# Decoder layers two and three per half of the nodes, and the first half's attention on VectorE

### Which function is being tuned?

```python
d = gelu(h @ d0_w + d0_b)
d = gelu(d @ d1_w + d1_b)          # second layer, 1024 x 1024
d = d @ d2_w + d2_b                # third layer, 1024 x 256
x = layernorm(x + layernorm(h + d, ln2_g, ln2_b))
Q, K, V = ((x @ W).reshape(N, 8, 32) for W in (Wq, Wk, Wv))
score = softmax(einsum('nhd,ngd->nhg', Q, K) / sqrt(32))
x1 = einsum('nhg,ngd->nhd', score, V).reshape(N, 256)
msg = x1[dst] * x1[src]
attn_out = segment_sum(msg, dst)
```

### What was edited?

The second layer's 512-column products become two halves of 256 columns, each followed by its half of the third layer; its split weights now stay in memory whole. The norms go chunk by chunk. Chunks 0 and 1 are turned and projected between matmuls of the second half's second layer, and their scores and outputs are both multiplied and summed on VectorE, with no identity matmuls. Of the late half, chunk 2 (`ADDED`) has its sums on TensorE and chunk 3 on VectorE. GpSimd takes over the sums of the GRU weights and biases. The weights of the output projection and the feed-forward part are loaded after the second half's second layer.

```diff
 # sync engine
             sp.wait_ge(d1_done, KD)
             for dst, src in ((wqk, wqk_d), (wv, wv_d)):
                 ...
+            sp.wait_ge(d1_done, 2 * KD)
             for dst, src in ((wo, wo_d), (f1_w, f1_d), (f2_w, f2_d)):
 # GpSimd
+            pool.wait_ge(gru_loaded, 32)
+            ih, hh = (x[:, :, 0:2 * H] for x in (w_ih, w_hh))
+            pool.tensor_tensor(ih, ih, hh, ALU.add).then_inc(rz_weights, 1)
             pool.wait_ge(rows_loaded, 16)
             for i, (norm_bias, bias) in enumerate((("ln1_b", "d2_b"), ("t_ln1_b", "f2_b"))):
-                pool.tensor_tensor(bias_sum[:, i], row(norm_bias), row(bias), ALU.add).then_inc(bias_sums, 2)
+                pool.tensor_tensor(bias_sum[:, i], row(norm_bias), row(bias), ALU.add).then_inc(bias_sums, 1)
 ...
 # ScalarE
+            def gelu_1_out(half, m):
+                i = 2 * KD + half * KD + m
+                act.wait_ge(d1_done, half * KD + m + 1)
+                if half and m == 0:
+                    act.wait_ge(d2_done, 2)
+                gelu_split_out(i, d1_bank(half, m), col("d1_b", m), d1_hi[:, m])
 ...
+            wv_turned <- wv
+            gelu_1_out(1, 0)
+            chunk_columns(0)
+            qkv(0)
+            gelu_1_out(1, 1)
+            chunk_columns(1)
+            qkv(1)
+            gelu_1_out(1, 2)
+            gelu_1_out(1, 3)
+            exponential(0, 2, 1)
+            gelu_1_out(1, 4)
+            gelu_1_out(1, 5)
+            wqk_turned <- wqk
+            gelu_1_out(1, 6)
+            gelu_1_out(1, 7)
 ...
+            chunk_columns(2)
             qkv(2)
+            chunk_columns(3)
             qkv(3)
+            exponential(2, 4, 2)
+            act.wait_ge(prod_summed, 2)
+            nc.scalar.activation(x1[:, ADDED], ps[:, OUT_BANK, 0:H], ACT.Copy).then_inc(x1_out, 1)
 # VectorE
             for m in range(KD):
-                rest_gelu(2 * KD + m, N, d1_hi[:, m], d1_lo[:, m])
+                rest_gelu_1(0, m)
                 if m + 2 < KD:
                     rest_d1w(m + 2)
-                if m < 2:
-                    for far in range(2):
-                        add_counts(COUNTS - 1, m, far)
+                if m < 4:
+                    add_counts(COUNTS - 1, m // 2, m % 2)
 ...
+                if m == 6:
+                    dve.wait_ge(rows_loaded, 16)
+                    dve.wait_ge(bias_sums, 1)
+                    rows_after(0, "ln1_g", None, bias_row(0), hats[0])
+                    ln2_bias(0)
 ...
+            def summed_scores(c):
+                dve.wait_ge(qkv_out, 2 * c + 1)
+                link(nc.vector.tensor_tensor(*plain_scores(c)))
+                link(nc.vector.tensor_reduce(probs[:, c], plain_scores(c)[0], AX_X, ALU.add))
 ...
+            def make_out_terms(c):
+                ...
+                link(nc.vector.tensor_tensor(out_terms(c), sm, v, ALU.mult))
+            def sum_out_terms(c):
+                ins = nc.vector.tensor_reduce(x1[:, c].rearrange("p (h d) -> p h d", h=HEADS), out_terms(c), AX_X, ALU.add)
+                ins.then_inc(x1_ready, 1)
+            sum_and_stats(0)
+            first = norms[0]
+            rows_after(1, "ln1_g", None, bias_row(0), hats[0])
+            between_norms(0, first)
+            ln2_bias(1)
+            sum_and_stats(1)
+            attention_in(0, first + 1)
+            rest_gelu_1(1, 0)
+            between_norms(1, first + 2)
+            attention_in(1, first + 3)
+            summed_scores(0)
+            rest_gelu_1(1, 1)
+            summed_scores(1)
+            less_top(0, 2)
+            rest_gelu_1(1, 2)
+            rest_gelu_1(1, 3)
+            softmax(0, 2, 1)
+            make_out_terms(0)
+            rest_gelu_1(1, 4)
+            sum_out_terms(0)
+            dve.wait_ge(x1_ready, 1)
+            make_out_terms(1)
+            rest_gelu_1(1, 5)
+            rest_gelu_1(1, 6)
+            sum_out_terms(1)
+            rest_gelu_1(1, 7)
+            sum_and_stats(2)
+            ...
+            between_norms(2, first)
+            sum_and_stats(3)
+            attention_in(2, first + 1)
+            ...
+            between_norms(3, first + 2)
+            ...
+            attention_in(3, first + 3)
+            # products of chunks 2 and 3, sums of chunk 2 on TensorE
 # TensorE
+            def layer_d1(half, between):
+                for m in range(KD):
+                    n = half * KD + m
+                    if n >= 3:
+                        pe.wait_ge(gelu_out, 2 * KD + n - 2)
+                    if half == 0:
+                        pe.wait_ge(d1w_split, m + 1)
+                    cols_m = slice(m * P, (m + 1) * P)
+                    for k in range(KD):
+                        if m == 0:
+                            pe.wait_ge(gelu_split, half * KD + k + 1)
+                        ops = passes(d1w_hi[:, k, cols_m], d1w_lo[:, k, cols_m], d0_hi[half][:, k], d0_lo[half][:, k])
+                        for i, (a, b) in enumerate(ops):
+                            last = nc.tensor.matmul(d1_bank(half, m), a, b, start=(k == 0 and i == 0), stop=(k == KD - 1 and i == 2),
+                                                    skip_group_check=True)
+                        if k < KD - 1 and (m, k) in between:
+                            between[m, k]()
+                    last.then_inc(d1_done, 1)
 ...
+            layer_d1(0, {})
+            layer_d2(0)
+            layer_d1(1, {(1, 2): lambda: turn_chunk(0), (1, 5): lambda: qkv(0),
+                         (2, 0): lambda: turn_chunk(1), (2, 4): lambda: qkv(1)})
+            layer_d2(1)
+            keep_warm(4, 4)
+            turn_chunk(2)
+            keep_warm(2, 4)
+            qkv(2)
+            turn_chunk(3)
+            keep_warm(2, 4)
+            qkv(3)
 ...
+            add_up(ADDED, SCORE_BANK, 1)
+            ...
             for at in range(2):
                 for half in range(2):
                     gather(at, half)
+            add_up(ADDED, OUT_BANK, 2)
             gather(2, 0)
             gather(3, 0)
```

More of the change, by code:

```diff
@@ L36 @@
 KD = D // P
+NH = N // 2
 NC = N // P
@@ L127, in gnn_kernel @@
         mem[0] = ctx
+        late_mem = ExitStack()
+        mem[0] = late_mem
+        prod_late = sb("prod_late", [P, 2, HEADS * HEADS * DH])
+        cand = sb("cand", [P, NC, H])
+        h_rows = sb("h_rows", [P, NC, H])
+        f1_T = sb("f1_T", [P, 4, N])
+        late_mem.close()
+        mem[0] = ctx
+        d1w_lo_mem = ExitStack()
+        mem[0] = d1w_lo_mem
+        d1w_lo = sb("d1w_lo", [P, KD, D], F32R)
+        d1w_lo_mem.close()
+        mem[0] = ctx
         d1_w = sb("d1_w", [P, KD, D])
@@ L198, in gnn_kernel @@
         w_hh = sb("w_hh", [P, KH, 3 * H])
+        d_T = sb("d_T", [P, 4, NH])
+        v_early = sb("v_early", [P, 2, H])
+        probs = sb("probs", [P, NC, HEADS, HEADS])
+        top = sb("top", [P, NC * HEADS])
+        total = sb("total", [P, NC * HEADS])
         node_mlp_mem = ExitStack()
         mem[0] = node_mlp_mem
[L201 to L207, removed]
+        d0_hi, d0_lo = [], []
+        for half in range(2):
+            d0_hi.append(sb(f"d0_hi{half}", [P, KD, NH], F32R))
+            d0_lo.append(sb(f"d0_lo{half}", [P, KD, NH], F32R))
+        d1_hi = sb("d1_hi", [P, KD, NH], F32R)
+        d1_lo = sb("d1_lo", [P, KD, NH], F32R)
+        d1w_hi = sb("d1w_hi", [P, KD, D], F32R)
         d2w_hi = sb("d2w_hi", [P, KD, H], F32R)
@@ L215, in gnn_kernel @@
         mem[0] = second_mem
-        prod2 = sb("prod2", [P, HEADS * HEADS * DH])
         wqk = sb("wqk", [P, KH, 2 * H])
+        wqk_turned = sb("wqk_turned", [P, KH, 2 * H])
         wv = sb("wv", [P, KH, H])
+        wv_turned = sb("wv_turned", [P, KH, H])
+        x1 = sb("x1", [P, NC, H])
+        qk_late = sb("qk_late", [P, 2, 2 * H])
+        v_late = sb("v_late", [P, 2, H])
         wo = sb("wo", [P, KH, H])
@@ L221, in gnn_kernel @@
         f2_w = sb("f2_w", [P, 4, H])
[L222 to L233, removed]
+        sb("d1_stays", [P, 2, KD, NH])
+        rz = sb("rz", [P, NC, 2 * H])
+        one_less_z = sb("one_less_z", [P, NC, H])
+        kept = sb("kept", [P, NC, H])
         b_hi_lo = sb("b_hi_lo", [P, 4 * H], F32R)
         two_ones = sb("two_ones", [P, P], F32R)
[L236 to L240, removed]
+        prod_early = d0_w[:].rearrange("p k n -> p (k n)")
+        prod = (prod_early, prod_early, prod_late[:, 0], prod_late[:, 1])
+        qk_early = hat[:].rearrange("p (c j) f -> p c (j f)", j=2)
+        qk_rows = (qk_early[:, 0], qk_early[:, 1], qk_late[:, 0], qk_late[:, 1])
+        v_rows = (v_early[:, 0], v_early[:, 1], v_late[:, 0], v_late[:, 1])
         second_mem.close()
@@ L278, in sum_rows, with d1_bank, d2_rows, v_bank @@
             return group_sum[:, c]
+        def d1_bank(half, m):
+            return ps[:, D1_BANK[(half * KD + m) % 3], 0:NH]
+        def d2_rows(c):
+            return ps[:, 6 + c % 2, 0:H]
+        def v_bank(c):
+            return ps[:, V_BANK[c], 0:H]
```

(247 more changed lines are left out.)

116 lines of the change are left out of this document (40 added, 76 removed).

### What did one profiled run look like?

The page is one execution under the profiler, slowest core; times in us unless marked ns, Lnnn a source line. Parts: engine busy times, 40 slices in busy tenths (PEclk is TensorE's granted clock), DMA queues, the critical chain, the costliest instruction groups (busy, mean ns, idle before and its releaser), DMA issues.

```text
span 588.0 us, 8587 instructions
## 1 busy us (share of the span) xinstructions
PE 573.8 (98%) x3027; PEld 487.2 (83%) x3027; DVE 462.1 (79%) x791; ACT 368.6 (63%) x564; POOL 224.9 (38%) x211
## 2 busy tenths in 40 slices
PE   7999999999999999999999999999999999999995
PEld 5788888888888888888888888888888889677763
DVE  5986597777878887788998789879766566898767
ACT  6876786677777766777776678767366444311342
POOL 4065677566666544545444555530000010200101
PEclk9999999999999999999999999999999999999998
DMA  8265487375577626556563875323172404000001
GB/s 287 90 206 205 157 267 234 96 269 173 177 218 199 211 94 227 159 158 209 166 203 115 309 244 183 104 82 91 46 289 106 150 2 144 0 2 0 1 0 36
DMA packets 34504, 86.86 MB, mean 148 GB/s; under 512 B 3872, under 2 KB 23200, under 8 KB 29856
## 3 DMA queue, kind: packets, MB, share of 16 engines
q1 hardware_dynamic: 27264, 67.09, 36.6%
q0 software_dynamic: 6912, 19.10, 8.6%
q10 hardware_dynamic: 288, 0.13, 0.1%
HBM read 66.69 MB, written 19.62 MB: 147 GB/s over the span
## 4 chain that ended last, share of the span: by engine, by line
PE 85%; DVE 8%; ACT 2%; issue 2%; POOL 1%; DMA 1%; POOLq 0%; ACTq 0%
PE ps L1381 28%; PE ps L1441 10%; PE ps L1599 7%; PE ps L1447 5%; PE ps L1423 5%; PE ps L1484 5%; PE ps L1419 5%; PE ps L1418 4%; PE ps L1561 4%; PE ps L1640 2%; PE ps L1486 2%; PE ps L1696 1%; PE ps L1611 1%; PE ps L1630 1%; DVE hi_pack L910 1%
## 5 line engine op out<-in xcount | busy, mean ns | idle before, releaser
L499 POOL DMA_INDIRECT sorted_rows<-m,place x120 | 167.1, 1392 | 150.8 <-ACT m L562 122.7
L545 ACT ACTIVATE m_hi<-ps,cols 128x512 fp32r<-128x512 f32 x128 | 88.6, 692 | 65.7 <-PE ps L1381 40.5
L879 DVE TENSOR_TENSOR m_lo<-m_out,m_hi 128x512 fp32r<-128x512 f32 x128 | 88.6, 693 | 49.6 <-ACT m_out L547 46.7
L1381 PE MATMUL ps<-x_hi,w_hi 128*128 128x512 f32 x244 | 95.5, 391 | 0.0
L1381 PE MATMUL ps<-x_lo,w_hi 128*128 128x512 f32 x244 | 95.5, 391 | 0.0
L1381 PE MATMUL ps<-x_hi,w_lo 128*128 128x512 f32 x244 | 95.2, 390 | 0.0
L547 ACT ACTIVATE m_out<-ps,cols 128x512 f32<-128x512 f32 x128 | 88.4, 690 | 0.0
L753 DVE TENSOR_TENSOR x_lo<-x_raw,x_hi 128x1024 fp32r<-128x1024 f32 x62 | 73.1, 1219 | 5.3 <-ACT x_hi L539 5.3
L1441 PE MATMUL ps<-w_lo,m_hi 128*128 128x256 f32 x256 | 64.2, 283 | 0.0
L1441 PE MATMUL ps<-w_hi,m_hi 128*128 128x256 f32 x256 | 64.0, 283 | 0.0
L562 ACT ACTIVATE m<-m_in 128x512 f32<-128x512 f32 x64 | 39.5, 634 | 38.9 <-DVE m_in L892 38.9
(11 more groups left out here) (239 smaller groups left out, 1140.8 us busy)
## 6 DMA issues: line engine op xcount, KB each, us to landing
x_raw<-in_edges_dram SPq DMA_DIRECT2D x31, 1024.0 KB, 6.2
sorted_raw<-sorted_rows SPq DMA_DIRECT2D x24, 647.5 KB, 4.4
sorted_raw<-sorted_rows SPq DMA_DIRECT2D x6, 518.0 KB, 4.1
d_w<-in_d_dram SPq DMA_DIRECT2D x3, 1024.0 KB, 4.7
d_w<-in_d_dram SPq DMA_DIRECT2D x1, 3072.0 KB, 9.8
rows<-in_rows_dram SPq DMA_DIRECT2D x1, 2176.0 KB, 8.3
sorted_rows<-m,place POOLq DMA_INDIRECT x120, 4.4
w_raw<-in_w_dram SPq DMA_DIRECT2D x4, 256.0 KB, 6.0
```

Of the source, the lines that this page charges most:

```text
L499: pool.indirect_dma_start(out=sorted_d, out_offset=bass.IndirectOffsetOnAxis(ap=place[:, at:at + 1], axis=0), in_=m2[:, b % 2, t], in_offs ...
L545: nc.scalar.activation(out_hi[:, m], ps[:, bank], ACT.Gelu, bias=col(bias, m)).then_inc(hi_signal, 1)
L879: nc.vector.tensor_tensor(lo[:, m], m_out[:, m], hi[:, m].bitcast(F32), ALU.subtract).then_inc(done, 1)
L1381: last = nc.tensor.matmul(out, left, right, start=(k == 0 and i == 0), stop=(k == KE - 1 and i == 2))
```

### What were the times without the change?

| what | before |
|---|---|
| median of 3 runs | 589.87 us (589.52 to 590.2) |
| span of the profiled execution, first to last instruction | 588.0 us |
| mean granted TensorE clock | 0.997 |
| TensorE busy | 573.8 us (98%) |
| VectorE busy | 462.1 us (79%) |
| ScalarE busy | 368.6 us (63%) |
| GpSimd busy | 224.9 us (38%) |
| chain that ended last: TensorE, VectorE | 85%, 8% |

### Did it help?

Change in run time: +0.86%.

| | before | after |
|---|---|---|
| median | 589.95 us (589.52 to 590.2) | 594.88 us (593.6 to 596.56), 4 runs each |
| ratio | | 1.0086, 95% interval 1.0071 to 1.0101 |
| span of the profiled execution | 588.0 us | 593.6 us |
| mean granted TensorE clock | 0.997 | 0.989 (0.989 to 0.995 over the runs) |

A forecast was written before the change was run, and what follows sets the result against it. TensorE bounds the chain to the third layer's end, near 511, then a VectorE-TensorE relay; norms 7, score and projection wait 3.7, sums 3.7 and 11.2 us give a gather at 536.5, the rest unchanged: 587.4 us, range 583.5 to 590.8.

The forecast's parts named there:

- late sums: Identity-matrix sums on TensorE, after the third layer and last projection: entered at 3.7 us, ahead of 11.2 us to the gather.
- TensorE's price: Second and third layers: 384 narrow matmuls cost 2.5 us more; two chunks' projections and turns, 5.2 and 0.4 us, move in.
- an estimated 1.5 us of small waits: Up to the third layer's end: weight remainders with half the time, bias rows arriving just in time; end moves to near 511.
- VectorE's load beside the second half's layers: Early attention's products and sums, 18.3 us, with norms, softmax and splits: about 32 us in some 34 us, fits barely.
- the way to the other side: VectorE's in-order queue overruns its window, delaying the third layer's last splits; 4 us of it give 591.5 us.
- The gain itself: At the gather of the attention's result: 536.5 against 538.96 before, 2.4 us gained, from VectorE work done earlier.

### Why was the prediction wrong?

The forecast was 587.4 us, a gain of 2.5, with 583.5 to 590.8 as its range; the kernel took 594.88, 4.9 us more than before. The main cause of the slowdown is two places where TensorE stands idle and then works at the lower clock. Ahead of the third layer's last matmuls of the first half, VectorE waits for row constants, and TensorE for VectorE: 3.04 us of wait and 1.6 us of clock. Ahead of the late sums of the output products, TensorE waits 3.63 us for VectorE's products; that wait itself lies beside VectorE's work and costs nothing, but the lower clock behind it costs 2.8 us. With the load of the constants made earlier and twelve spare matmuls ahead of the late sums, the same kernel took 590.53 us, 1.0004 times the kernel before (0.9995 to 1.0014).

1. TensorE's price, 2.5 us for twice as many matmuls of half the width and 5.6 us for two chunks' projections: right. The second half's second layer, with the projections in it, ran from 481.84 to 510.12, 28.3 us, where half of the 46.1 us forecast for 384 narrow matmuls and the 5.6 us make 28.7.

2. For the waits ahead of the first half's third layer the forecast entered "an estimated 1.5 us of small waits", for the weights' remainders and for bias rows (part of the row constants) that "arrive just before" that layer. This step failed. Already in the trace before, the load issued at 463.02 us reached GpSimd's sum at 471.5, while by the forecast's own terms the layer starts between 469.3 and 470.8: the rows come behind its start. In the changed kernel the load was issued at 463.05 us as before, because it still waits for the last additions of edge counts, while the third layer now starts at 471.3 us and not at 489.8. The constants were read at 473.2, behind a wait of 3.3 us in VectorE's queue, and the last remainder stood behind them. About 1.4 us of this was VectorE slowed by GpSimd's additions: its two row sums took 1.16 and 1.63 us, and 0.68 and 0.69 in the kernel in which GpSimd's additions of the GRU's weights and biases were cut to one column. TensorE waited 3.04 us. Its 27 remaining matmuls then took 4.81 us (477.03 to 481.84) where 120 ns each make 3.24, so 1.6 us went to the clock. The weights' remainders cost another 1.6 us: with the wait and the clock 6.2 us where 1.5 had been entered. With the counts added earlier, so that the load came earlier, the long wait fell to 0.3 us and the time to 591.89 us.

3. The late sums were entered at 3.7 us, as the trace before shows them; they took 6.51. This term was mis-sized because what stands ahead of them was not carried over. Before, TensorE had more sums and the first gathers to do, waited 0.18 us at this point and had full clock; the change takes those sums away, and the gathers alone leave it idle for 3.63 us. The granted clock behind that was 0.50, the lower of its two levels. With twelve spare small matmuls in the gap as the only edit, the sums took 3.73 us and the kernel 592.32 us. The Trainium skill says in "TensorE: Matmul & The Clock Gate", section "HAM oscillation — how this bites in real kernels", that a TensorE which waits between bursts of matmuls is put back to half its clock and begins the next burst slowly. The trace agrees in these two places (0.53 and 0.50 behind 3.04 and 3.63 us without a matmul), but not every time: in one execution a wait of 3.5 us was followed by 27 matmuls in 3.50 us.

4. VectorE's load beside the second half's layers, about 32 us of work in some 34 us, "barely" fits: it did fit (VectorE was busy for 29.3 of the 34.6 us from 481.84 to 516.43), and the way to the other side that the forecast named, an overrun there, cost only one wait of 0.3 us. The loss came half a layer earlier, where VectorE was held by late data and by GpSimd's additions.

5. The gain itself, 2.4 us at the gather, is shown at most in part. With the long wait removed and the gap filled the kernel was as fast as before and no faster. GpSimd's additions of the GRU's weights and biases, which the change moves there from VectorE, cost about 1.0 us: cut to one column, on top of the two edits, they left 589.54 us (588.28 to 590.3, beside 589.9 to 590.96). The Trainium skill says in "SBUF — State Buffer", section "SBUF: two separate sides", that VectorE and GpSimd share a pair of ports, and that a VectorE operation with two inputs in SBUF and a GpSimd operation that reads SBUF exclude each other for a whole instruction. The trace agrees: a subtraction of 0.42 us took 2.26 us while GpSimd added for 2.36 us, and ended 0.27 us after it. With the norm biases' sums cut too, the kernel took 589.52 us, 0.9986 times before (0.9977 to 0.9995), and in a profiled execution of 588.66 us its gather began 1.1 us earlier, not 2.4. It still waits 2.2 us for the weights' remainders, for which the forecast had allowed a part of 1.5 us. That these 2.2 us are the whole rest was not tried. The clock takes a part too: with only the GRU's additions cut, the profiled execution lost 1.7 us at the lower clock in chunk 2's projections (4.51 us for 2.82). In how many executions that happens no trace shows, so what is left of the gain stays open.

The sum closes on the profiled execution: the gather came at 544.6 us and not at 536.5, 8.1 us late. By the forecast's terms the first half's second and third layers end at 476.6 (446.26 + 23.05 + 5.77 + 1.5); they ended at 481.84, 5.3 us late, and the late sums took 2.8 us too long. What lies between came out as forecast, in sum.

### What carries over to other kernels?

When a stage is cut in halves, the first half's consumer starts much earlier: list every load and every sum that it or its producer's queue waits for, with the time at which each is issued, and move those that stay where they were. When work is taken from TensorE, look at what it did ahead of the next burst on the chain; if too little is left there, price that burst at the lower clock as well. A sum that seems free on GpSimd can cost VectorE almost as much as the sum lasts: here 1.84 us of 2.36.

### What did the runs show of the hardware?

The lower clock did not come in every execution. Behind a wait of 3.04 us ahead of the third layer's last matmuls the granted clock fell to 0.53; in the kernel with spare matmuls ahead of the late sums, a wait of 3.5 us in the same place was followed by full clock. Behind a wait of 1.74 us ahead of chunk 2's turn and projections the clock was 0.78 and then 0.67 in one profiled execution, and 1.00 with the same wait in the changed kernel.

The times spread as well. The changed kernel's four runs took 593.6 to 596.56 us with mean clocks of 0.995 to 0.989, and the kernel with the remainder ahead of the constants took 591.23 to 596.32 us, with 0.997 to 0.989. With both idle stretches shortened, ten runs took 589.9 to 590.96 us; with GpSimd's sums cut as well they lay 2.0 us apart again (588.28 to 590.3, and 588.34 to 590.31). The kernel before took 589.5 to 590.83 us over 27 runs.
